# Four raw buffers instead of two for the routed weights, and five slots instead of six in the combine

### What does this kernel compute?

```python
x = x + conv_attention(ctx, ctx, layernorm(x), ssm_kernel, D, 8)
h = layernorm(x)                                   # 4096 tokens of 512
scores = softmax(h @ gate_w)                       # 8 experts
topk_w, topk_idx = top_k(scores, 2)
g = silu(h @ w_gate[e]) * (h @ w_up[e])            # 512 -> 352, each expert e
routed = sum over the two chosen e of topk_w * (g @ w_down[e])
shared = silu(h @ sw_gate) * (h @ sw_up) @ sw_down # 512 -> 704 -> 512
x = x + routed + shared
```

### What was edited?

The routed pieces get four raw buffers. Two are the kernel's own, as before; the other two lie in the room of the high and low down weights of the last two experts. From piece 18 on, the first of these two experts' pieces, only the two own buffers are used, and the pieces begin in two of every three steps instead of every step. The load of a piece now waits for the low half of whichever piece had its buffer before. The peaks are cleared once at the start, in the fused stage and in the window. The combine has five slots instead of six.

```diff
-    def __init__(self, ..., tag, slots=1, plain_down=False):
+    def __init__(self, ..., tag, own, more=(), slot_of=None, plain_down=False):
+        slots = own + len(more)
+        self.slot_of = slot_of or (lambda n: n % slots)
-        self.raw = [sb(f"raw{i}", [...]) for i in range(slots)]
+        self.raw = [sb(f"raw{i}", [...]) for i in range(own)]
+        self.raw += more
...
     def load(self, eng, step):
         for e, kind, n, m in self.pieces("load", step):
-            if n >= self.slots:
-                eng.wait_ge(self.lo_done, n - self.slots + 1)
+            i = self.slot_of(n)
+            before = [m for m in range(n) if self.slot_of(m) == i]
+            if before:
+                eng.wait_ge(self.lo_done, before[-1] + 1)
...
+    def clear(self, dve):
+        dve.memset(self.peaks[:, :, :], 0.0).then_inc(self.chain, 1)
+        dve.wait_ge(self.chain, 1)
...
-        begins = lambda n: 2 * n if n < 4 else n + 4
+        LATE = 3 * (E - 2)
+        begins = lambda n: 2 * n if n < 4 else n + 4 if n < LATE else n + 4 + (n - LATE) // 2
...
-        split = SplitPieces(nc, c, s, *routed_w, piece_at, "w_w_", slots=2)
+        raw_too = [a[:, E - 2:E, :, :].rearrange("p e c l -> p (e c l)").bitcast(F32) for a in routed_w[1][2:4]]
+        split = SplitPieces(nc, c, s, *routed_w, piece_at, "w_w_", 2, raw_too, lambda n: n % 4 if n < LATE else n % 2)
...
-        SL = 6
+        SL = 5
         r, g = sb("r", [P, SL, L]), sb("g", [P, SL, 2, L])
```

More of the change, by code:

```diff
@@ L92, with __init__ @@
 class SplitPieces:
-    def __init__(self, nc, ctx, s, sources, parts, scales, piece_at, tag, slots=1, plain_down=False):
+    def __init__(self, nc, ctx, s, sources, parts, scales, piece_at, tag, own, more=(), slot_of=None, plain_down=False):
         self.s, self.sources, self.parts, self.scales = s, sources, parts, scales
-        self.piece_at, self.slots, self.plain_down = piece_at, slots, plain_down
+        self.piece_at, self.plain_down = piece_at, plain_down
+        slots = own + len(more)
+        self.slot_of = slot_of or (lambda n: n % slots)
         self.F, self.L, self.LB, self.FB = s["F"], s["L"], s["LB"], s["FB"]
@@ L103, in __init__ @@
         sem = lambda n: ctx.enter_context(nc.semaphore(tag + n))
-        self.raw = [sb(f"raw{i}", [P, max(self.LB * self.F, self.FB * self.L)]) for i in range(slots)]
+        self.raw = [sb(f"raw{i}", [P, max(self.LB * self.F, self.FB * self.L)]) for i in range(own)]
+        self.raw += more
         self.peaks, self.peak = sb("peaks", [P, slots, 2]), sb("peak", [P, slots, 2])
@@ L133, in loads_until @@
     def loads_until(self, n):
-        return 16 * sum(2 if m % 3 == 2 else 1 for m in range(n + 1) if m % self.slots == n % self.slots)
+        return 16 * sum(2 if m % 3 == 2 else 1 for m in range(n + 1) if self.slot_of(m) == self.slot_of(n))
     def load(self, eng, step):
         for e, kind, n, m in self.pieces("load", step):
-            if n >= self.slots:
-                eng.wait_ge(self.lo_done, n - self.slots + 1)
-            for (raw, _, _), src in zip(self.views(kind, e, n % self.slots), self.sources(kind, e)):
+            i = self.slot_of(n)
+            before = [m for m in range(n) if self.slot_of(m) == i]
+            if before:
+                eng.wait_ge(self.lo_done, before[-1] + 1)
+            for (raw, _, _), src in zip(self.views(kind, e, i), self.sources(kind, e)):
                 raw = raw if len(raw.shape) == 3 else raw.rearrange("p (c l) -> p c l", c=1)
-                eng.dma_start(raw, src).then_inc(self.loaded[n % self.slots], 16)
+                eng.dma_start(raw, src).then_inc(self.loaded[i], 16)
+    def clear(self, dve):
+        dve.memset(self.peaks[:, :, :], 0.0).then_inc(self.chain, 1)
+        dve.wait_ge(self.chain, 1)
     def peaks_of(self, dve, step):
@@ L148, in peaks_of @@
                 continue
-            i = n % self.slots
+            i = self.slot_of(n)
             dve.wait_ge(self.loaded[i], self.loads_until(n))
@@ L170, in scale_of @@
                 continue
-            i = n % self.slots
+            i = self.slot_of(n)
             dve.wait_ge(self.peak_done, m + 1)
             dve.tensor_tensor(self.peak[:, i, 0:1], self.peak[:, i, 0:1], self.peak[:, i, 1:2], ALU.max).then_inc(self.chain, 1)
-            dve.wait_ge(self.chain, 2 * m + 1)
+            dve.wait_ge(self.chain, 2 * m + 2)
             dve.tensor_scalar(self.inv[:, i, :], self.peak[:, i, 0:1], TINY, 1.0 / PEAK, ALU.max, ALU.mult).then_inc(self.chain, 1)
-            dve.wait_ge(self.chain, 2 * m + 2)
+            dve.wait_ge(self.chain, 2 * m + 3)
             dve.tensor_scalar(self.scales[:, e, kind:kind + 1], self.inv[:, i, :],
@@ L606, in piece_at @@
             return [] if n is None else [divmod(n, 3)]
-        split = SplitPieces(nc, c, s, shared_sources, shared_parts, shared_scales, piece_at, "a_w_", slots=2, plain_down=True)
+        split = SplitPieces(nc, c, s, shared_sources, shared_parts, shared_scales, piece_at, "a_w_", 2, plain_down=True)
         block = c.enter_context(nc.Block())
@@ L935, in _ @@
             shared.begin_dve(dve)
+            split.clear(dve)
             def statistics(which, src, u, n, stats_done, moments_done):
```

### What did one profiled run look like?

One profiled execution on the slowest core, in us unless ns is written; L12 is line 12 of the kernel. 1 busy time (PEld: TensorE's weight loads), 2 busy tenths in 40 slices (PEclk: granted clock), 3 DMA queues, 4 the chain that ended last, 5 costly groups with the idle time before them and its releaser, 6 DMA issues. The chain is left out here.

```text
span 1489.4 us, 28946 instructions
## 1 busy us (share of the span) xinstructions
PE 1214.1 (82%) x8222; PEld 913.3 (61%) x8223; DVE 863.7 (58%) x1869; ACT 553.5 (37%) x928; POOL 668.8 (45%) x679
## 2 busy tenths in 40 slices
PE   0363699999999999879877786999999999999300
PEld 0353689889988988646655554666666666666100
DVE  1374688888888888427655562444444444444355
ACT  2232355445445444113232221344444444444100
POOL 1355877777777777100466520222222222221475
PEclk9886899999999999999998898999999999999755
DMA  4242355455465453322544441222222222222599
GB/s 112 75 110 69 86 170 156 138 171 152 139 172 158 141 167 115 107 95 67 125 140 127 119 132 56 71 82 81 85 85 85 85 85 85 82 81 77 187 380 357
DMA packets 96843, 186.25 MB, mean 125 GB/s; under 512 B 13315, under 2 KB 21649, under 8 KB 96800
## 3 DMA queue, kind: packets, MB, share of 16 engines
q1 hardware_dynamic: 82640, 145.58, 32.1%
q0 software_dynamic: 14160, 40.13, 8.5%
HBM read 124.54 MB, written 61.12 MB: 125 GB/s over the span
## 5 line engine op out<-in xcount | busy, mean ns | idle before, releaser
L1357 PE MATMUL e_ps_gu<-gu_hi,e_xT 128*128 x1152 | 283.0, 315 | 0.0
L804 PE MATMUL a_ps_y<-a_kv_hi,a_toep_hi 128*128 128x288 f32 x640 | 205.4, 321 | 55.4 <-issue 48.5
L745 POOL TENSOR_TENSOR a_halves<-a_prods 128x512 f32<-128x512 f32 x128 | 163.2, 1287 | 71.3 <-DVE a_quarters L1007 47.0
L804 PE MATMUL a_ps_y<-a_kv_lo,a_toep_hi 128*128 128x288 f32 x640 | 194.1, 303 | 0.0
L804 PE MATMUL a_ps_y<-a_kv_hi,a_toep_lo 128*128 128x288 f32 x640 | 193.6, 302 | 0.0
L733 POOL TENSOR_TENSOR a_kv_lo<-a_kv,a_kv_hi 128x2304 fp32r<-128x2304 f32 x32 | 166.3, 5196 | 46.1 <-ACT a_kv_hi L886 36.7
L1357 PE MATMUL e_ps_gu<-gu_lo,e_xT 128*128 x576 | 181.1, 314 | 0.0
L1332 POOL COPY e_row_at<-slot_row 128x1 uint32 x72 | 26.8, 372 | 315.2 <-PE e_ps_x L1349 285.4
L804 PEld LDWEIGHTS a_ps_y<-a_kv_hi,a_toep_hi 128*128 128x128 f32 x640 | 125.9, 197 | 59.1 <-issue 57.7
L1357 PEld LDWEIGHTS e_ps_gu<-gu_hi,e_xT 128*128 128x128 f16 x1152 | 113.2, 98 | 53.3 <-issue 0.4
L1449 DVE SCALAR_TENSOR_TENSOR e_hid<-e_ps_gu,scales,e_gated 128x352 f32<-128x352 f32 x72 | 42.0, 583 | 173.6 <-PE e_ps_gu L1357 173.6
(11 more groups left out here) (200 smaller groups left out, 2906.6 us busy)
## 6 DMA issues: line engine op xcount, KB each, us to landing
y_sorted<-e_y SPq DMA_DIRECT2D x72, 256.0 KB, 2.0
a_c_in<-in_ctx SPq DMA_DIRECT2D x32, 256.0 KB, 4.0
a_x_in<-in_x SPq DMA_DIRECT2D x32, 256.0 KB, 4.1
a_toep_hi<-kpad SPq DMA_DIRECT2D x32, 256.0 KB, 3.6
a_toep_lo<-kpad SPq DMA_DIRECT2D x32, 256.0 KB, 4.3
a_x_again<-in_x SPq DMA_DIRECT2D x32, 256.0 KB, 3.5
x_rows<-a_x SPq DMA_DIRECT2D x32, 256.0 KB, 4.2
xn_rows<-a_xn SPq DMA_DIRECT2D x32, 256.0 KB, 4.2
```

The lines of the kernel that those rows point to most:

```text
L745: pool.tensor_tensor(halves[:, lb, :, :].rearrange("p s (b j) -> p s b j", j=HD), pr[:, 0:FULL], pr[:, FULL:HD], ALU.add).then_inc(halves_ ...
L804: mm = pe.matmul(out, w[:, u, t], m[:, u, r, :].rearrange("p b n -> p (b n)"), start=(ib == 0 and k == 0), stop=(ib == lb and k == 2))
L1357: mm = pe.matmul(out, xT[:, u, a, kb, :], b[:, bass.ds(e, 1), kb, k * F:(k + 1) * F].rearrange("p a f -> p (a f)"), start=(kb == 0 and n = ...
```

### How fast was the old version?

| What | Value |
|---|---|
| Median of three runs | 1488.57 us |
| Profiled execution: its own time, its span | 1491.16 us, 1489.4 us |
| Busy over the span: TensorE, VectorE, ScalarE, GpSimd | 1214.1, 863.7, 553.5, 668.8 us |
| 720 to 760 us: TensorE busy, granted clock | 33.15 of 40 us, 0.91 |
| 800 to 840 us: TensorE busy, granted clock | 30.32 of 40 us, 0.83 |
| 1405 to 1489 us: share of DMA engines busy, rate | 0.99, 368 GB/s |

### What was expected?

In the window TensorE should set the pace but was taken to run behind a chain through the weight loads. The sum was 1488.6 - 25 (window) + 1.5 (combine) = 1465 us, 8 times in 10 between 1453 and 1479 us.

### Did it help?

Faster: a run takes 1.6% less time than it did.

The changed kernel takes 1466.3 us (median of four runs, 1463.83 to 1468.85), against 1489.99 us for the kernel before: a ratio of 0.9836 with a 95% interval of 0.98 to 0.9871. The profiled execution took 1468.61 us, with a span of 1466.9 us.

The account below looks back on a forecast made before the run.

Parts of the forecast that it names:

- Main cause: loads that start a step earlier: Window after the fused stage: with four buffers the odd weight load follows the even one at once; some 25 us back.
- The last six pieces, spread wider over two buffers, cost little: End of the window: the last six pieces, spread wider over two buffers, were to cost little; no size given.
- Two thirds of the 38.7 us back: Window: about two thirds of TensorE's 38.7 us wait for the hidden tile's low part returns, some 25 us.
- The store that lands sooner: Window, SyncE's order: without the odd load ahead of it, the x2 store should land sooner; no separate size.
- Two loads at once delay each other: Window: paired weight loads delay each other and x2 transfers, even waits grow; with combine loss 1495 us; slower given 0.04.
- Five combine slots instead of six: Combine: one slot fewer shortens the residual's lead and may cost 1 to 2 us, 1.5 us in the sum.

### Why was the prediction right in its total and wrong in two of its terms?

The prediction said 1465 us, 25 us gained in the window and 1.5 us lost in the combine, and the kernel took 1466.3 us, 23.7 us faster by the medians. Steps are counted here by VectorE's low part of the hidden tile, one in each of the window's 32 steps. In an even step the weight load goes out behind the reload of the residual rows (x2), which waits for their store; in an odd step it went out, in the kernel before, about 1 us ahead of that store. Point by point:

**Main cause: loads that start a step earlier. Right.** The kernel is faster in the main because the weights of odd steps now land before VectorE gets to their peaks. The prediction was that TensorE runs behind a chain: a weight lands, VectorE takes its peak, and only then writes the low part of the hidden tile that TensorE waits for. Four buffers, it said, let the load of an odd step go out a step earlier. So it was: with the four buffers alone the kernel took 1474.05 us against 1493.95 us (ratio 0.987), and steps 9 to 24 of the window fell from 139.42 to 123.91 us. In the kernel before, the peaks of the odd steps from 9 to 21 waited 19.9 us; with the change, and with the buffers alone, they do not wait, while those of the even steps from 8 to 20 still do (27.6 us before, 20.9 us with the change). That the wait is for the landing the trace before bears out: in all 13 waits that show no releaser the peak begins within 0.1 us of the landing of its load. It is shown from the other side too: with two buffers and the odd load put behind the store, some 1.5 us later in its step, the waits of the odd steps grew from 19.9 to 43.7 us and the kernel took 1514.64 us.

**"The last six pieces, spread wider over two buffers, cost little": wrong in sign.** They are a second source of the gain. With the spread alone the kernel took 1483.86 us against 1493.95 us (ratio 0.9945), and the last eight steps fell from 56.43 to 46.82 us. The prediction treated the spread as the price of going back to two buffers. A step without a piece has no landing to wait for, and the pieces after it get more lead: the waits for the peaks of these six fell from 22.0 us to 8.2 us. There was room to use: the pieces now end at step 30 of 32, where they ended at step 28.

**"Two thirds of the 38.7 us back": the right size, by the wrong account.** The 38.7 us were TensorE's wait for the low part in the kernel before, and the 25 us were to come out of it, by the buffers. It fell by only 14.4 us (38.7 to 24.3), and with the buffers alone by 8.6 us (to 30.1). But steps 9 to 32 lost 27.5 us. There TensorE's time without a matmul fell by 15.8 us (from 27.98 + 6.95 to 17.27 + 1.91, length less busy time in steps 9 to 24 and in steps 25 to 32), and its busy time by 11.7 us (from 111.44 + 49.48 to 104.15 + 45.06), for the same matmuls (843 and 841 records of them in the two traces). The second term was not in the sum at all: the granted clock rose from 0.89 to 0.94 in the first of these stretches and from 0.94 to 1.00 in the second. TensorE in the kernel before, after such a wait, from its timeline, and the stretch around it (columns: start and end, length, busy us of TensorE, its weight loads, VectorE, ScalarE, GpSimd, granted clock, share of DMA engines, GB/s):

```profile
753.58 0.80 PE L1181 MATMUL w_ps_y<-shared_down_hi,w_hT_hi 128*128 128x512 f32 x1 [3.94 <-DVE w_hT_lo L1234]
754.18 0.63 PE L1181 MATMUL w_ps_y<-shared_down_lo,w_hT_hi 128*128 128x512 f32 x1
754.60 0.63 PE L1181 MATMUL w_ps_y<-shared_down_hi,w_hT_lo 128*128 128x512 f32 x1
...
753.19:757.73 4.54, 4.15 (x10) 2.96 (x11) 1.27 (x6) 1.47 (x1) 3.46 (x5) 0.50 0.87 275
```

From 744.00 to 749.60 us TensorE was busy without a gap, at a granted clock of 1.00. After 3.94 us of waiting a down matmul took 0.63 us, and the granted clock from 753.19 to 757.73 us is 0.50, the level of 1.2 GHz; where TensorE had waited only 0.61 us, the same one took 0.39 us (at 823.36 us). In the last eight steps of the changed kernel the clock is 1.00, the level of 2.4 GHz. The Trainium skill (TensorE: Matmul & The Clock Gate, section "Part 1: The HAM clock gate") puts it as "the default state is throttled, and activity releases the throttle"; the stretches here agree, from a clock of 0.89 with TensorE busy for 80% of the time to 1.00 with 96%.

**The store that lands sooner: true, and of little use by itself.** The prediction expected the odd load to stop delaying the store, and the next even load to gain by that. In steps 11 to 21 the x2 reload follows its store after 3.2 to 5.0 us, where it was 5.5 to 9.0. But with two buffers and the store put ahead of the odd load, the even load was held by the buffer: the waits of the even steps fell only from 27.6 to 25.4 us, and the time rose by 20.7 us, since the odd load came later. No run moved the store without moving the odd load. With four buffers, putting the even load ahead of the x2 reload cut the waits of the even steps from 20.9 to 11.2 us, but the odd steps then waited 9.8 us, and steps 9 to 24 shortened only from 121.42 to 120.82 us.

**Two loads at once delay each other: the strongest rival, partly true.** The prediction's strongest way to the other side was that loads issued together land later and the waits of even steps grow, to 1495 us. The landing times, issue to landing of all loads into the two own raw buffers, first the kernel before and then the changed one (smallest, median, largest):

```profile
DMA to landing us min/median/max: 3.7/4.6/8.9
```

```profile
DMA to landing us min/median/max: 4.4/6.3/9.1
```

The median load takes 1.7 us longer. It did not turn the result, since the odd waits went away whole and the even ones did not grow: the weight peaks of even steps waited 3.0 us each in the mean of seven (20.9 us), against 3.9 us before.

**Five combine slots instead of six: "1 to 2 us", not to be seen.** VectorE waited once for the residual, 1.0 us. From the first gather to the end of the span the combine took 94.9, 94.9 and 93.8 us in three traces with five slots, 94.0, 94.2 and 93.8 us in three with six. GpSimd issues a gather about every 1.3 us, 64 in 83 to 84 us, with either number. No run changed the slots alone.

So the mechanism was right, but that the total came out within 2 us was luck: a gain that was missed (the spread) and a term that was missing (the clock) made up for waits that fell less than forecast.

What stays open: why loads land later in the changed kernel. They share the DMA engines with each other and with the x, x2 and routing-table transfers, and no run took these away one at a time.

### What carries over to other kernels?

Where an engine waits for a load in every step, look at which loads can go out earlier and which still stand behind something else; here a deeper set of buffers took away the waits of the first kind only. Spreading the work over steps that have none is as good a way to take a wait off the path, and costs no memory. A wait that stalls TensorE is worth more than its own length where the granted clock falls behind it, so price it by the whole stretch, with its clock, and not by the wait's row.

### What was not expected of the hardware?

Putting a store of 256 KB ahead of the weight load in each odd step, which sends the load out some 1.5 us later in its step, cost 20.7 us. A higher busy share was not a higher rate: with the weight load put ahead of the x2 reload, the DMA engines were busy 0.73 of steps 9 to 24 at 145 GB/s, where the changed kernel had 0.56 at 148 GB/s. And where TensorE waited 15.8 us less, the same matmuls took 11.7 us less, as the granted clock rose.
